# Graph layer with experts: own rows of each block of targets computed in the edge stage from transposed rows kept on chip

### Which function is being tuned?

```python
xn = _layernorm(x)
msg_1_1 = xn @ W1_1 + b1_1;  msg_2_1 = xn @ W2_1 + b2_1
msg_1_2 = xn @ W1_2 + b1_2;  msg_2_2 = xn @ W2_2 + b2_2
def _coo_sum(rows, cols, msg_in, msg_out):
    return zeros.at[rows].add(relu(msg_in[rows] + msg_out[cols]))
msgs = concat([_coo_sum(src, dst, msg_1_1, msg_2_1), _coo_sum(dst, src, msg_1_2, msg_2_2)], -1)
x = x + relu(xn @ Wr + br + msgs @ Wo + bo) + linear_attention(xn)
x = x + experts(_layernorm(x))          # top-1 routing in node order, capacity per expert
```

### Which lines change?

The product for the own rows leaves `project`. `keep` now holds all normalized rows transposed (features on partitions), and in the edge stage, one window ahead, ScalarE copies the 4 x 32 columns of the window's targets out of it, TensorE multiplies them with the weights `ww` into `p_win`, and ScalarE and VectorE split the result into three bf16 parts in place of the load from `wtab`. The bias of the own rows is added to the gather rows instead. As `keep` is taken, the 50 tiles of `xn @ Wr` go through a small buffer to a table `hktab` in DRAM and are loaded again in `nodes`. Nodes lie tile after tile (`(t p)` in place of `(p t)`), which changes the count in `route`. `general` builds `wtab` itself when it runs.

```diff
 # project, TensorE: one product per tile in place of two
-                    for pt, c, done, free in ((p_g, 0, s_mg, s_gc), (p_w, 2, s_mw, s_full)):
-                        for k in range(2):
-                            last = nc.tensor.matmul(pt[0:P, s % 2, :], xT[:, s % 2, k, :], w[:, k, c * D:(c + 2) * D],
+                    for k in range(2):
+                        last = nc.tensor.matmul(p_g[0:P, s % 4, :], xT[:, k, s * P:(s + 1) * P], w[:, k, :],
 # project, ScalarE and VectorE: the eviction moves, the split goes
-                    nc.scalar.copy(gs[0:P, s % 2, :], p_g[0:P, s % 2, :]).then_inc(s_gc, 1)
-                    nc.scalar.copy(ws[0:P, s % 4, 0, :], wf[0:P, s % 2, :]).then_inc(s_hi, 1)
-                    nc.scalar.copy(ws[0:P, t % 4, 1, :], r1[0:P, t % 2, :]).then_inc(s_mid, 1)
-                    V.tensor_tensor(r1[0:P, t % 2, :], wf[0:P, t % 2, :], ws[0:P, t % 4, 0, :], ALU.subtract
-                    V.tensor_tensor(ws[0:P, t % 4, 2, :], r1[0:P, t % 2, :], ws[0:P, t % 4, 1, :], ALU.subtract
-                    V.tensor_tensor(wf[0:P, s % 2, :], p_w[0:P, s % 2, :], bias4[0:P, 0, :], ALU.add).then_inc(s_full, 1)
+                    V.tensor_tensor(gs[0:P, s % 4, :], p_g[0:P, s % 4, :], bias4[0:P, 0, :], ALU.add).then_inc(s_gc, 1)
 # project, GpSimd: only the gathers of neighbours, paced by s_xT
-                pool.tensor_copy(keep[:, t:t + 1, 0:2 * P], ...
+            for h in range(NH):
+                if h % 2 == 0:
+                    pool.wait_ge(s_xT, GATHER0 + h // 2 + 1)
+                neighbours(h)
 # edges, SyncE
-                for s in range(NS):
-                    sp.dma_start(win[s * W:(s + 1) * W, b, :, :], tabs.window[bass.ds(firsts[s], W), :, :]
+            def node_rows(j, b, w):
+                for r in SPLIT:
+                    sp.dma_start(rows_k[r, bass.ds(w - TT, 1), :], hkst[r, b:b + 1, :]).then_inc(s_hk[b], 16)
 # edges, ScalarE: take and evict in step 0, high in step 1, middle at the start of step 3
+            def take(i):
+                firsts = [act.value_load(ix.base_i[0:1, bass.ds(i + s * NWS, 1)], min_val=0, max_val=N)
+                          for s in range(NS)]
+                for s in range(NS):
+                    S.copy(own[:, s, :, :], xn_t[:, :, bass.ds(firsts[s], W)]).then_inc(s_take, 1)
+            def high(i, b):
+                S.copy(win[:, b, 0, :], p_win[:, b, :]).then_inc(s_js, 1)
+            def middle(i, b):
+                S.copy(win[:, b, 1, :], rest[:, :]).then_inc(s_js, 1)
-                if c == 1 and past(i, 1):
+                if c == 0 and past(i, 1):
                     evict(i - 1, 1 - b, j - 1 + b)
 # edges, TensorE: after the spreading of step 1
+            def own_rows(i, b):
+                for k in range(2):
+                    for u in range(NS):
+                        last = T.matmul(p_win[u * W:(u + 1) * W, b, :], own[:, u, k, :],
+                                        ix.ww[:, k, :], start=(k == 0), stop=(k == 1))
 # edges, VectorE: in steps 2 and 3
+            def first_rest(i, b):
+                V.tensor_tensor(rest[:, :], p_win[:, b, :], win[:, b, 0, :], ALU.subtract).then_inc(s_jr, 1)
+            def low(i, b):
+                V.tensor_tensor(win[:, b, 2, :], rest[:, :], win[:, b, 1, :], ALU.subtract).then_inc(s_jr, 1)
 # nodes
                         sp.dma_start(part[r, c:c + 1, :], rows[r, bass.ds(s, 1), :]).then_inc(s_ld[c], 16)
+                        sp.dma_start(hk[r, c:c + 1, :], rows_k[r, bass.ds(s, 1), :]).then_inc(s_ld[c], 16)
-                    pool.tensor_tensor(xw[0:P, b:b + 1, :], keep[0:P, bass.ds(s, 1), :], bh[0:P, 0:1, :],
+                    pool.tensor_tensor(xw[0:P, b:b + 1, :], hk[0:P, c:c + 1, :], bh[0:P, 0:1, :],
```

More of the change, by code:

```diff
@@ L64, in graph_moe_kernel @@
         tabs.gather = dram("gtab", [TROWS, GW])
-        tabs.window = dram("wtab", [TROWS, 3, 2 * D], BF16)
+        tabs.window = dram("wtab", [TROWS, 2 * D])
+        tabs.node = dram("hktab", [N, D])
         tabs.halves = dram("halves", [HR, 4 * 64], I16)
@@ L105, in graph_moe_kernel, with turned @@
         ex = Expert(a, sem, sb, ctx)
-        nodes(nc, a, ex, sem, sb, ps, msum, ntab, ident, x_sb, keep, logits, out)
+        nodes(nc, a, ex, sem, sb, ps, tabs, msum, ntab, ident, x_sb, logits, out)
         route(nc, sem, sb, ps, upper, x_sb, keep, logits, slots)
         experts(nc, ex, sem, sb, ps, ntab, ident, keep, slots, out)
+def turned(keep):
+    return keep[:, :, :].rearrange("p t d -> p (t d)")
 class Tables:
@@ L146, in project @@
     XC = (0, 10, 30, TT)
-    FREE = 36
     GATHER0 = 8
     with ExitStack() as st:
-        early = keep[:, :, :].rearrange("p t d -> p (t d)")
+        early = turned(keep)
+        HIGH = 2000
         def region(start, cols, dt):
             return early[:, start:start + cols].bitcast(dt)
[L154 to L165, removed]
+        raw = region(HIGH, RG * 256, I32).rearrange("p (g k e) -> p g k e", g=RG, k=2)
+        rawf = region(TT * D // 2 + HIGH, RG * 256, F32).rearrange("p (g k e) -> p g k e", g=RG, k=2)
+        xT = early.rearrange("p (k n) -> p k n", k=2)
+        recs = sb(st, "recs", [128, RG, 2, 2, 64], I16)
+        key = sb(st, "keys", [128, RG, 128], U16)
+        relrow = sb(st, "relrow", [128, RG, 128], BF16)
         lohi = sb(st, "lohi", [128, 2, 2 * RG], I32)
@@ L178, in project @@
         dst_f = nbl[:, :, :, :].rearrange("p h r e -> p (h r e)")[:, 0:RG * 256].bitcast(F32)
+        hots = nbl[:, :, :, :].rearrange("p h r e -> p (h r e)").bitcast(BF16)
+        hot_lo = hots[:, 0:RG * 256].rearrange("p (t n) -> p t n", n=128)
+        hot_hi = hots[:, RG * 256:RG * 256 + 2 * RG * NH].rearrange("p (t n) -> p t n", n=NH)
         four = sb(st, "four", [128, 128])
@@ L191, in project @@
         junk = sb(st, "junk", [128, 1])
-        w = sb(st, "w", [128, 2, 4 * D])
+        w = sb(st, "w", [128, 2, 2 * D])
         bias4 = sb(st, "bias4", [128, 2, 2 * D])
-        zero = sb(st, "zero", [128, 3 * D])
+        zero = sb(st, "zero", [128, 2 * D])
         eps = sb(st, "eps", [128, 1])
@@ L199, in project @@
         xn = sb(st, "xn", [128, 2, D])
[L200 to L204, removed]
+        gs = sb(st, "gs", [128, 4, 2 * D])
         p_col = ps(st, "p_col", [128, 7, 512])
         p_one = ps(st, "p_one", [128, 512])
-        p_T, p_g, p_w = p_one, p_col[:, 0:2, :], p_col[:, 2:4, :]
+        p_T, p_g = p_one, p_col[:, 0:4, :]
         cols = p_col[:, :, :].rearrange("p b n -> p (b n)")
@@ L235, in project @@
         s_xT = sem("a_xT")
-        s_kept = sem("a_kept")
+        s_tail = sem("a_tail")
         s_mg = sem("a_mg")
-        s_mw = sem("a_mw")
         s_gc = sem("a_gc")
[L240 to L249, removed]
+        s_stg = [sem(f"a_stg{b}") for b in range(4)]
+        rows_g = tabs.gather[0:N, 0:2 * D].rearrange("(t p) d -> p t d", p=P)
         block = st.enter_context(nc.Block())
@@ L273, in _ @@
                                      a[name].unsqueeze(0).to_broadcast([128, D])).then_inc(s_w, 16)
[L275 to L288, removed]
+            for s in range(TT):
+                sp.wait_ge(s_gc, s + 1)
+                for r in SPLIT:
+                    sp.dma_start(rows_g[r, s:s + 1, :], gs[r, s % 4:s % 4 + 1, :]).then_inc(s_stg[s % 4], 16)
             for b in range(4):
-                sp.wait_ge(s_stw[b], 32 * ((TT - b + 3) // 4))
+                sp.wait_ge(s_stg[b], 32 * ((TT - b + 3) // 4))
         @block.gpsimd
@@ L325, in _ @@
             pool.wait_ge(s_hist, 1)
[L326 to L340, removed]
+            pool.wait_ge(s_hist, 4)
+            pool.wait_ge(s_recd, 16 * 3)
+            for h in range(NH):
+                if h % 2 == 0:
+                    pool.wait_ge(s_xT, GATHER0 + h // 2 + 1)
+                neighbours(h)
         @block.scalar
@@ L402, in _ @@
                           nbl[:, :, :, :].rearrange("p h r e -> p h (r e)").bitcast(F32)).then_inc(s_zst, 16)
-            act.wait_ge(s_zst, 16 * 6)
+            act.wait_ge(s_zst, 16 * 4)
+            act.wait_ge(s_rowd, 16 * 5)
+            act.wait_ge(s_recd, 16 * 3)
         @block.vector
@@ L407, in _ @@
             V = nc.vector
+            V.memset(xT[:, :, N:TT * D // 2], 0.0).then_inc(s_tail, 1)
             V.memset(zero[:, :], 0.0).then_inc(s_dv, 1)
@@ L603, in edges @@
         s_relu = sem("e_relu")
-        s_win = [sem(f"e_win{b}") for b in range(2)]
+        s_jw = sem("e_jw")
+        s_take = sem("e_take")
+        s_jr = sem("e_jr")
+        s_js = sem("e_js")
+        s_hk = [sem(f"e_hk{b}") for b in range(2)]
         s_rows = sem("e_rows")
@@ L645, in edges @@
         flag = sb(st, "flag", [1, 4])
+        rest = sb(st, "rest", [128, 2 * D])
+        hkst = sb(st, "hkst", [128, 2, D])
+        xnT = turned(keep)
+        xn_t = xnT.rearrange("p (k n) -> p k n", k=2)
+        xn_w = xnT[:, 0:2 * (TT * D // 2)].rearrange("p (k n) -> p k n", k=2)
+        own = sb(st, "own", [128, NS, 2, W])
```

(157 more changed lines are left out.)

76 lines of the change are left out of this document (26 added, 50 removed).

### What does the profiler show before the change?

How to read it: one execution, slowest core, us unless ns; L and a number is a source line. 1 busy time by engine, 2 the same in 40 slices (tenths; PEclk the granted TensorE clock), 3 DMA queues, 4 the chain that set the end, 5 groups by cost and what they waited for, 6 DMA issues and landing times. The chain is left out here.

```text
span 3051.6 us, 50981 instructions
## 1 busy us (share of the span) xinstructions
PE 2145.4 (70%) x12724; PEld 877.1 (29%) x12724; DVE 2069.6 (68%) x4105; ACT 1296.9 (42%) x1771; POOL 1827.6 (60%) x1971
## 2 busy tenths in 40 slices
PE   2994666666666666576666666666655984999997
PEld 1441111111111111111111111111112873676675
DVE  4785888888888777778777787767663664222222
ACT  1652544544445544444444444444442330333333
POOL 2532777777777777777777777777773431223222
PEclk7997888888888888888877787888896996999999
DMA  7666898898988889988898898988985662123320
GB/s 179 196 186 201 273 277 274 274 275 275 277 275 273 276 273 277 274 266 273 276 277 273 274 275 275 278 271 276 275 270 185 207 190 55 58 65 112 81 57 1
DMA packets 274920, 679.43 MB, mean 223 GB/s; under 512 B 75337, under 2 KB 112396, under 8 KB 274475
## 3 DMA queue, kind: packets, MB, share of 16 engines
q0 software_dynamic: 139360, 500.09, 53.8%
q1 hardware_dynamic: 116698, 172.88, 19.0%
q10 hardware_dynamic: 18792, 5.64, 0.8%
HBM read 592.97 MB, written 91.44 MB: 224 GB/s over the span
## 5 line engine op out<-in xcount | busy, mean ns | idle before, releaser
L786 POOL DMA_INDIRECT gb<-gtab,gidx x1616 | 1532.4, 948 | 529.4 <-issue 465.8
L1031 ACT ACTIVATE gb<-gb 128x1024 f32<-128x1024 f32 x808 | 853.9, 1057 | 1083.0 <-DVE gb L861 1044.0
L861 DVE TENSOR_TENSOR gb<-gb,p_bc 128x1024 f32<-128x1024 f32 x808 | 949.5, 1216 | 319.4 <-DMA gb<-gtab,gidx 294.3
L1097 PE MATMUL p_bc<-win,hotT 32*128 32x512 bf16 x4848 | 401.2, 441 | 643.3 <-DVE gb L861 617.1
L1111 PE MATMUL p_win<-gb,edge_hot 128*32 128x512 f32 x3232 | 555.5, 767 | 68.6 <-ACT gb L1031 64.7
L1097 PEld LDWEIGHTS p_bc<-win,hotT 32*128 32x128 bf16 x4848 | 96.9, 99 | 1057.5 <-DVE gb L861 946.3
L870 DVE SCALAR_TENSOR_TENSOR equal<-gb,p_op 128x512 bf16<-128x512 int16 x404 | 273.6, 677 | 0.0
L1785 POOL DMA_INDIRECT out<-y,slot_out x64 | 66.0, 1031 | 345.1 <-DVE y L1872 328.9
L1915 PE MATMUL p_y<-w,hT 128*128 128x256 f32 x1024 | 222.4, 379 | 0.7 <-ACT hT L1803 0.7
L1903 PE MATMUL p_hid<-tokT,w 128*128 128x512 f32 (+1 forms) x512 | 213.6, 578 | 0.9 <-DVE tokT L1841 0.9
L1915 PEld LDWEIGHTS p_y<-w,hT 128*128 128x128 f32 x1024 | 193.9, 190 | 27.5 <-ACT hT L1803 1.5
(11 more groups left out here) (260 smaller groups left out, 2189.6 us busy)
## 6 DMA issues: line engine op xcount, KB each, us to landing
win<-wtab SPq DMA_DIRECT2D x404, 96.0 KB
gb<-gtab,gidx POOLq DMA_INDIRECT x1616
msum<-wres SPq DMA_DIRECT2D x388, 64.0 KB
wtab<-ws SPq DMA_DIRECT2D x50, 336.0 KB
w<-in_L_ffn_w SPq DMA_DIRECT2D x16, 1024.0 KB, 6.4
rows<-relrows SPq DMA_DIRECT2D x404, 32.0 KB
gtab<-gs SPq DMA_DIRECT2D x50, 224.0 KB
nparts<-msum SPq DMA_DIRECT2D x50, 224.0 KB
```

The source lines that it names most:

```text
L786: pool.indirect_dma_start(gb[:, c, s, :], None, tabs.gather, bass.IndirectOffsetOnAxis(gidx[:, b, s, c:c + 1], 0)).then_inc(s_g[c], 16)
L861: V.tensor_tensor(gb[:, c, u, 0:2 * D], gb[:, c, u, 0:2 * D], p_bc[:, u, :], ALU.add).then_inc(s_add, 1)
L1031: S.activation(gb[:, c, u, 0:2 * D], gb[:, c, u, 0:2 * D], ACT.Relu).then_inc(s_relu, 1)
L1097: last = T.matmul(p_bc[:, u, :], hotT[strip, b, c * 128:(c + 1) * 128], win[strip, b, k, :], start=(k == 0), stop=(k == 2))
```

### How fast was the old version?

| | before |
|---|---|
| median of 3 runs | 3049.43 us (3046.52 to 3049.58) |
| profiled execution: its time, its span | 3053.34 us, 3051.6 us |
| TensorE, VectorE, ScalarE, GpSimd busy | 2145.4, 2069.6, 1296.9, 1827.6 us |
| DMA moved, mean | 679.43 MB, 223 GB/s |
| mean granted TensorE clock | 0.864 of full speed |

### What happened to the run time?

Run time went up by 3.4%.

The change made the kernel slower: a median of 3157.2 us (4 runs, 3135.94 to 3164.0) against 3049.51 us, a ratio of 1.034 (95% interval 1.0288 to 1.0392).

The account below looks back on a forecast made before the run. TensorE was taken to bound projection, GpSimd's gathers (with VectorE short of room) the edge stage, and SyncE's issue nearly to fill nodes: 3049 - 50 + 45 + 38 = about 3082 us, predicted as 3080, range 2985 to 3125 us.

Parts of the forecast that it names:

- GpSimd's gather issue sets the floor of the edge stage: Edge stage: 1616 gathers at 1.25 us set a 2025 us floor, so loading 39 MB fewer buys nothing.
- VectorE's two subtractions (1.35 us a window): Edge stage, windows 2 to 33: added VectorE work doesn't fit into its 0.6 us a window of waiting for gathers.
- Its wait for the square should grow: Edge stage: VectorE's 0.9 us a window wait for ScalarE's square grows, with eviction, copies and register loads before step 1's relu.
- 1.4 us a window over 32 windows, 45 us: Edge stage, windows 2 to 33: the added work and waits lengthen each window by 1.4 us, 45 us more.
- later windows have room: Edge stage, windows after 2 to 33: the added work fits there, so no time was added for them.
- Two more loads a tile stretch `nodes` by 38 us: Nodes stage: SyncE's issue is nearly full at 3.2 us a tile; about 0.75 us more each, 38 us over 50 tiles.
- The projection saves 50 us: Projection loop: half of eight matmuls a tile and two VectorE splits go; about 194 us falls to about 145 us.
- The strongest way to faster: Rival over all three stages: only a projection saving of about 70 us shows, near 2980 us; chance of faster 0.25.

Follow-up runs that it names:

- the good order: Changed kernel with column copies and register loads one window ahead and the high part's eviction behind the square, all work kept: 3039.57 us, 0.9954 of before.

### Why the prediction had the direction right and the size wrong

The kernel was forecast slower, at 3080 us within 2985 to 3125 us; it took 3157.2 us (ratio 1.034). The main cause of the slowdown is the place of one small piece of work in ScalarE's order. The edge stage goes window by window, four steps each, and ScalarE takes a relu in every step. Between the relu of step 0 and that of step 1 it now loads four block starts into registers (1.26 us in which it computes nothing) and copies the next window's columns (0.69 us). TensorE's own-row product waits for these copies, 47.7 us in 18 windows; its sums and next spreading stand behind that product, and ScalarE's next relu and its square for the attention's sums stand behind the copies. VectorE and GpSimd's ring of gathers then wait in turn: 2143.0 us from first to last gather in place of 2039.9. With the same copies done one window ahead, and nothing left out, the kernel took 3046.8 us, and the kernel before 3052.9 us beside it; with the square also moved ahead of the copy that takes out the own rows' high bf16 part, 3039.6 us and 2044.3 us.

The direction was therefore partly luck: the same work in another order is not slower. Whether the register loads or the copies weigh more, and how much of the time goes over ScalarE's own queue and how much over TensorE's, was not tried apart.

- *GpSimd's gather issue sets the floor of the edge stage, so fewer bytes buy nothing there.* Right. In windows 2 to 33 the DMA share fell from 0.90 to 0.84 with the good order (0.76 as made), and the best pace was the old one, 320 gathers in 400 us, 1.25 us each, of which 0.95 us is the gather instruction on GpSimd. The Trainium skill's page "Perfetto Trace Analysis", section "What "DMA-bound" means", lists the issuing engine's sequencer, whose time is descriptor generation and not data movement, beside the DMA engines themselves as what a DMA-bound kernel may be bound by. The trace agrees: the pace stays at 1.25 us while the DMA share changes from 0.90 to 0.84.
- *VectorE's two subtractions (1.35 us a window) don't fit into the 0.6 us for which it waited for gathers.* Wrong. They fit: with the copies moved ahead and the square first VectorE was busy 363.8 of 400 us (344.9 before) and the pace was that of before. The step counted only the wait for gathers as room, but VectorE's waits for other engines were room too: its wait for the square fell to 0.4 us a window once the square stood first. In the order as made, where VectorE was busy only 324.8 of 400 us, the new waits had used that room up: there the kernel without the two subtractions took 3078.5 us, with 2083.7 us from first to last gather, 59 us less.
- *Its wait for the square should grow, since eviction, copies and register loads stand before step 1's relu.* Right in kind, but the sum had no term for it: its 1.4 us a window are about the two subtractions alone. The wait grew by 2.0 us a window (0.9 to 2.9), and ScalarE's order was only one of two paths. That TensorE's in-order queue would hold the sums and the next spreading behind a product that waits for ScalarE was not in the sum. With only the square moved ahead the wait halved and the kernel still took 3138.4 us, since VectorE then waited for the spreading (29.4 us in place of 10.7). The Trainium skill's page "PSUM — Partial Sum Buffer", section "Engine vs sequencer instructions", says that ScalarE's, VectorE's and GpSimd's queues are strictly first in, first out, and that matmuls start and complete in program order. The trace agrees: 1.95 us of early work on ScalarE delayed what was queued behind it there, and on TensorE what was queued behind the product that needed it.
- *1.4 us a window over 32 windows, 45 us; later windows have room.* This is the term that failed: the edge stage grew by 103.1 us. Windows 2 to 33 lost 2.1 us each (68.5 us). Windows 50 to 81, which have no square but the same extra comparisons, lost 0.9 us each (27.7 us) and had been put at nothing. There the delay came over the spreading: VectorE waited 51.8 us for it between 1500 and 1900 us, and no such wait stands in the traces of before or with the copies one window ahead.
- *Two more loads a tile stretch `nodes` by 38 us, as SyncE's issue is nearly full.* Right: the period went from 3.2 to 4.3 us and the stage from 170.8 to 217.6 us. With the loads left out behind the first four tiles it was 176.3 us, so they cost 41 us.
- *The projection saves 50 us.* Too little: the edge stage's first gather came 74.4 us earlier. VectorE and GpSimd were thought to bound what remained at about 145 us; the loop took 124 us, from the first statistics at 62.2 to the last matmul's end at 186.5, where before it took 191 us (64.1 to 254.8). The saving is real; it was spent twice over in the edge stage and `nodes`.
- *The strongest way to faster: VectorE's work hides in its waits, SyncE has room, the loop falls to 120 us.* The loop did come near it, and the work does hide once the copies are moved; SyncE had no room. Its 2980 us was not reached in any run: with the copies ahead `nodes` still takes most of the projection's saving.

### What carries over to other kernels?

When work moves into a tight in-order pipeline, ask of each engine's queue not only whether the busy time fits, but what stands behind the new instruction and what it waits for; a copy that feeds the next iteration belongs one iteration ahead, where nothing urgent stands behind it. Before taking bytes away from a stage with a high DMA share, look whether the issuing engine is the one that sets the pace. And a halved wait that leaves the time unchanged may only have moved: read the waits of all engines again after each edit.

### What did the runs show of the hardware?

Four register loads from on-chip memory on ScalarE, ahead of copies whose address they give, took 0.28 us each in its sequencer and 2.3 us together with the register operations between them. In the order as made 1.26 us of this (the median of all windows) stood out as time in which ScalarE computed nothing, 1.55 us with the copies one window ahead. SyncE's DMA issues with a register in the address stood about 0.52 us apart in `nodes`, so eight of them set a tile's 4.3 us. The pace of GpSimd's indirect gathers, 1.25 us for 128 rows, was the same at DMA shares of 0.90 and 0.84.
